# One chunk more between the expert projections and the down projection, and one PSUM bank for down

## The chip, the cores and the metric

The kernel runs on the 8 cores of one Trainium2 chip. Each core takes one sample of the batch (512 tokens of 128 channels) through the whole network, with its own copy of all weights; the cores exchange nothing. The metric is the device time in microseconds (us) of the slowest core, the median of the timed runs.

## The reference, cut to what matters

Two transformer-like layers: attention, a mixture of experts, a state-space layer, and two windowed-attention layers with their feed-forwards. Only the mixture of experts is changed. For 512 tokens `x` (after a layer norm), 8 experts with 352 hidden units each, and the router's two largest probabilities as weights (all other weights are zero):

```
g = einsum('th,eih->tei', x, gate_w)
u = einsum('th,eih->tei', x, up_w)
h = silu(g) * u
y = einsum('tei,ehi,te->th', h, down_w, w_te)      # x + y goes on
```

All experts are computed for all tokens. Everything is float32.

## The kernel before

The program is written by hand, one instruction stream for each engine. A global table of steps sets the order: `run_steps` goes through `s = 0, 1, 2, ...`, and on each engine the instructions of step `s` come ahead of those of step `s + 1`. `due(s, first, n)` hands out item `i` at step `first + 2 i`. So an item's place in its engine's queue is fixed by its first step, and an engine that waits at an item holds up all that stands behind it. Semaphores carry the dependences between engines.

The experts work on half of the tokens at a time (h = 0, then h = 1; 256 tokens), from steps `MOE = [114, 167]`. The 352 hidden units of an expert are cut into chunks of 128, 128 and 96, so a half has 24 chunks (c), and both have 48 (k = 24 h + c). One chunk goes through five engines' instructions, and each is named here once for all that follows:

- **pair k** (TensorE, L987 and L988): gate and up, 256 columns each, into the two halves of bank `ps[k % 2]`. Step MOE + 2c.
- **tanh and copy k** (ScalarE, L706 and L707): tanh(gate/2) into `sil`, up into `up`. Buffers k % 2. Step MOE + 2c.
- **silu k** (VectorE, L1499): (tanh + 1) * gate, reading the bank again, in place in `sil`. Step MOE + 2 + 2c.
- **product k** (GpSimd, L560): `hid[k % 2] = sil * up`. It waits for down k-2, which reads the same `hid`. Step MOE + 2 + 2c.
- **down k** (TensorE, L1000): two matmuls of 128 tokens each, accumulated over the three chunks of an expert in bank 2 or 3 (`2 + ge % 2`, `ge` being the expert's number over both halves). Step MOE + 4 + 2c, so that TensorE's order is pair 2, down 0, pair 3, down 1, ...

After the third chunk VectorE adds the expert's result, times the router's weight, to `x` (the **add**, L1511, two instructions, semaphore `m_added`). Pair k waits for silu k-2 (the bank is free), tanh k for product k-2 (the buffers are free).

Other work stands in the same queues. In h = 0 VectorE also does the end of the first attention for the second half of the tokens (`tail`: L1421 to L1444, then the residual and its normalisation, L1449 and L1348), and TensorE the transposes and projections that belong to it (L942, L949, L956, L963). Ahead of each half TensorE computes the router's logits (L977). At the start of h = 1 GpSimd makes the tables of the rotary embedding (L515 to L518). In h = 1 the state-space layer (`SSM`: L1093, L1099, L1105, L1113 on TensorE; L578, L571 and L572 on GpSimd; L1595 on VectorE) and the projections of the next attention for the first half (`PROJ`: L1245, L1253, L1269, L1279 on TensorE; L1676 to L1697 on VectorE) run between the chunks. After the last add VectorE normalises the second half for the state-space layer, and TensorE waits for that at L1093.

Of the kernel before, what the change touches and what calls it, by code (L numbers as in the profile page):

```python
# [14 lines left out]
ALU = mybir.AluOpType  # L15
ACT = mybir.ActivationFunctionType
# [41 lines left out]
def build(nc, io, out):  # L58
    with ExitStack() as ctx:
# [147 lines left out]

        hid = low[:, 0].rearrange("p (a q) -> p a q", a=2)

        up = wqk[:, 0:2 * TH // P].rearrange("p (a b) c -> p a (b c)", a=2)  # L210
        sil = low[:, 1].rearrange("p (a q) -> p a q", a=2)


        xr = sb("xr", [P, NT, P])
# [237 lines left out]
        def _(pool):  # L452
# [69 lines left out]
            def front(s):  # L522
                for _ in due(s, NORM0):
                    inverse_deviation(0, NT)

                    wait_loaded(pool, "first")
                    pool.wait_ge(rstd_ready[0], 1)
                    G.tensor_scalar(bqk[:, 0:4], bqk[:, 0:4], HD0 ** -0.5, None, ALU.mult).then_inc(scaled, 1)
                    G.tensor_scalar(wqk[:, 0:4], wqk[:, 0:4], HD0 ** -0.5, None, ALU.mult).then_inc(scaled, 1)
                for k in [*due(s, QK - 4, 7), *(k + 7 for k in due(s, PAIRS + 16)), *(k + 8 for k in due(s, PAIRS + 21))]:  # L530
                    turn_tables(k)
                for _ in due(s, PAIRS + 36):

                    need(mark(G.memset(q_bd[0:W, :, :, 1, :], 0.0)))
                    need(mark(G.memset(q_bd[W:P, :, :, 0, :], 0.0)))
                    G.memset(ht[W:P, 0:1], 0.0).then_inc(zeros_ready, 1)
                    pool.wait_ge(zeros_ready, 1)
                for q in quads_due(s, PAIRS + 12):
                    weights_of_block(q)
                for _ in due(s, POOLED + 28):  # L540

                    pool.wait_ge(rem_ready, 1)
                    G.tensor_tensor(gate_rem[:].rearrange("p t (n d) -> p (t n) d", d=HD0),
                                    remote.rearrange("p (n d) -> p n d", d=HD0),
                                    gr[:].unsqueeze(1).to_broadcast([P, NT * NH0, HD0]), ALU.mult).then_inc(gate_ready, 1)
                for _ in due(s, PAIRS + 30):

                    pool.wait_ge(x_loaded, 16)
                    G.tensor_tensor(resid[:], x_in[:], out_b[:].unsqueeze(1).to_broadcast([P, NT, P]),
                                    ALU.add).then_inc(resid_ready, 1)  # L550
                for h in range(NH):
                    for _ in due(s, TAIL[h] + 21):
                        inverse_deviation(1 + h, TT)
                    for c in due(s, MOE[h] + 2, NCH):

                        n, k = E_CHUNKS[c % 3][1], h * NCH + c
                        pool.wait_ge(m_silu, k + 1)
                        if k >= 2:
                            pool.wait_ge(m_down, k - 1)
                        G.tensor_tensor(hid[0:n, k % 2, :], sil[0:n, k % 2, :], up[0:n, k % 2, :],  # L560
                                        ALU.mult).then_inc(m_hid, 1)
                for i in due(s, SSM[0] - 10, 4):

                    if i == 0:
                        wait_loaded(pool, "rear")
                    rope_tables(i)
# [71 lines left out]
        def _(act):  # L638
# [56 lines left out]
            def experts(s, h):  # L695
                for _ in due(s, MOE[h] + 2):

                    act.wait_ge(m_shifted, h + 1)
                    A.activation(rt[:, h, 2], rt[:, h, 1], ACT.Exp).then_inc(m_exp, 1)
                for c in due(s, MOE[h], NCH):  # L700

                    n, k = E_CHUNKS[c % 3][1], h * NCH + c
                    act.wait_ge(m_made, k + 1)
                    if k >= 2:
                        act.wait_ge(m_hid, k - 1)
                    A.activation(sil[0:n, k % 2, :], ps[0:n, k % 2, 0:TH], ACT.Tanh, scale=0.5)  # L706
                    A.copy(up[0:n, k % 2, :], ps[0:n, k % 2, TH:2 * TH]).then_inc(m_tanh, 1)  # L707

            def front(s):
                for _ in due(s, NORM0 + 4):  # L710
# [149 lines left out]
        def _(pe):  # L860
# [105 lines left out]
            def experts(s, h):  # L966
# [13 lines left out]
                for c in due(s, MOE[h], NCH):  # L980

                    lo, n = E_CHUNKS[c % 3]
                    lo += (c // 3) * FI
                    k = h * NCH + c
                    if k >= 2:
                        pe.wait_ge(m_silu, k - 1)
                    T.matmul(ps[0:n, k % 2, 0:TH], gate_w[:, lo:lo + n], xt_h, start=True, stop=True)  # L987
                    T.matmul(ps[0:n, k % 2, TH:2 * TH], up_w[:, lo:lo + n], xt_h, start=True,  # L988
                             stop=True).then_inc(m_made, 1)
                for c in due(s, MOE[h] + 4, NCH):  # L990

                    e, n, k = c // 3, E_CHUNKS[c % 3][1], h * NCH + c
                    ge = h * NE + e
                    pe.wait_ge(m_hid, k + 1)
                    if c == 3 and h == 0:
                        pe.wait_ge(m_shifted, 1)
                    if c % 3 == 0 and ge >= 2:
                        pe.wait_ge(m_added, TT * (ge - 1))
                    for i in range(TT):
                        last = T.matmul(ps[:, 2 + ge % 2, i * P:(i + 1) * P], hid[0:n, k % 2, i * P:(i + 1) * P],  # L1000
                                        down_w[0:n, c, :], start=(c % 3 == 0 and i == 0), stop=(c % 3 == 2),
                                        skip_group_check=True)
                    last.then_inc(m_down, 1)
# [290 lines left out]
        def _(dve):  # L1294
# [199 lines left out]
            def experts(s, h):  # L1494
                for c in due(s, MOE[h] + 2, NCH):

                    n, k = E_CHUNKS[c % 3][1], h * NCH + c
                    dve.wait_ge(m_tanh, k + 1)
                    V.scalar_tensor_tensor(sil[0:n, k % 2, :], sil[0:n, k % 2, :], 1.0, ps[0:n, k % 2, 0:TH], ALU.add,  # L1499
                                           ALU.mult).then_inc(m_silu, 1)  # L1500
                router_weights(s, h)
                for e in range(NE):
                    for _ in due(s, MOE[h] + 6 * e + 12):

                        ge = h * NE + e
                        dve.wait_ge(m_down, 3 * (ge + 1))
                        if ge:
                            dve.wait_ge(m_added, TT * ge)
                        for i in range(TT):
                            t = TT * h + i  # L1510
                            V.scalar_tensor_tensor(x[:, t, :], ps[:, 2 + ge % 2, i * P:(i + 1) * P], w_te[:, t, e:e + 1],  # L1511
                                                   x[:, t, :], ALU.mult, ALU.add).then_inc(m_added, 1)

            def front(s):
# [393 lines left out]
```

## Time and profile before

| what | value |
|---|---|
| time, median of 3 runs | 366.79 us |
| the 3 runs | 361.8, 366.79, 370.5 us |
| the profiled execution | 362.6 us, span of its slowest core 360.8 us |
| spans of the 8 cores in it | 355.2 to 360.8 us |
| TensorE busy on that core | 287.2 us, 80% of the span |
| VectorE, ScalarE, GpSimd busy | 209.4, 156.7, 150.2 us |
| gate and up of the first chunk, last add | from 100.7 us, 195.6 us |

The profile shows one execution on its slowest core (core 2). Times count from the span's start. PE is TensorE's matmul, PEld its weight load, DVE VectorE, ACT ScalarE, POOL GpSimd. The expert stage takes about 95 us of the 361, a little over a quarter. A float32 matmul is two MATMUL instructions in the trace; their starts stand 0.2 us or so apart, and their durations overlap.

### The profile page before, as it was taken

What the parts mean: (1) busy time and instruction counts of PE and PEld (TensorE: products, weight loads), DVE (VectorE), ACT (ScalarE), POOL (GpSimd) and SP (SyncE); (2) the same over time, 40 slices, a digit from 0 to 9 for tenths busy, and PEclk for the clock granted to TensorE, in tenths of its full rate; (3) what the DMA queues carried; (4) which work ended last, traced back from release to release, by engine and by line L of the source; (5) the groups of instructions that cost most, each with busy time, mean ns of one, the idle gap of its engine ahead of it and who ended that gap; (6) DMA issues with size and microseconds to landing.
All of it is one profiled execution on the core that took longest, in us unless ns stands there. A gap on an engine that the chain in (4) does not pass through costs nothing. (4 is left out here: it accounts for less than half of the span.)

```text
span 360.8 us, 5314 instructions; the slowest of 8 cores (355.2 to 360.8 us)
## 1 busy us (share of the span) xinstructions
PE 287.2 (80%) x1745; PEld 200.8 (56%) x1745; DVE 209.4 (58%) x599; ACT 156.7 (43%) x437; POOL 150.2 (42%) x241
## 2 busy tenths in 40 slices
PE   6889888998798897899887885857689697286645
PEld 2334445665487785687566761624368574165533
DVE  2583553558668545645997449917873425982231
ACT  1434143555444442336424832644542844165423
POOL 2895650953524548844443514202420600511320
PEclk9695568899999999899959997678658679679978
DMA  5389940000000000000100002001000001100000
GB/s 117 53 259 329 315 109 1 2 2 0 2 0 4 0 2 1 0 2 0 30 0 3 0 2 58 1 0 32 0 1 2 0 3 32 27 0 16 3 0 15
DMA packets 10700, 12.81 MB, mean 36 GB/s; under 512 B 4464, under 2 KB 8624, under 8 KB 10288
## 3 DMA queue, kind: packets, MB, share of 16 engines
q1 hardware_dynamic: 10672, 12.47, 12.2%
q8 instruction: 14, 0.23, 0.3%
q14 instruction: 14, 0.11, 0.1%
HBM read 10.63 MB, written 0.26 MB: 30 GB/s over the span
## 5 line engine op out<-in xcount | busy, mean ns | idle before, releaser
L560 POOL TENSOR_TENSOR low<-low,wqk 128x256 f32<-128x256 f32 (+1 forms) x48 | 35.2, 736 | 42.6 <-DVE low L1499 38.8
L706 ACT ACTIVATE low<-ps 128x256 f32<-128x256 f32 (+1 forms) x48 | 18.3, 382 | 48.3 <-PE ps L988 43.9
L1000 PEld LDWEIGHTS ps<-down_w,low 128*128 128x128 f32 (+1 forms) x192 | 30.1, 202 | 9.4 <-POOL low L560 6.4
L987 PE MATMUL ps<-xt,gate_w 128*128 128x256 f32 (+1 forms) x96 | 31.5, 411 | 4.7 <-DVE low L1499 4.7
L1000 PE MATMUL ps<-down_w,low 128*128 128x128 f32 (+1 forms) x192 | 31.8, 291 | 3.8 <-POOL low L560 3.7
L483 POOL TENSOR_TENSOR rings<-rings,key_before 128x512 f32<-128x512 f32 x16 | 20.2, 1268 | 31.9 <-ACT rings L671 31.8
L1499 DVE SCALAR_TENSOR_TENSOR low<-low,ps 128x256 f32<-128x256 f32 (+1 forms) x48 | 19.9, 416 | 22.1 <-ACT wqk L707 21.9
L589 POOL TENSOR_TENSOR qr<-rope_a,rope_b 128x512 f32<-128x512 f32 x16 | 20.2, 1266 | 29.9 <-DVE ss L1686 29.9
L662 ACT ACTIVATE rings<-ps,maxes 128x128 f32<-128x128 f32 x64 | 19.9, 365 | 25.2 <-DVE maxes L1379 25.1
L988 PE MATMUL ps<-xt,up_w 128*128 128x256 f32 (+1 forms) x96 | 30.5, 401 | 0.0
L596 POOL TENSOR_TENSOR rings<-rings,wmax 128x512 f32<-128x512 f32 x16 | 16.7, 1051 | 30.8 <-DVE wmax L1719 30.8
L797 ACT ACTIVATE rings<-ps,wmax 128x128 f32<-128x128 f32 x64 | 22.6, 374 | 8.1 <-DVE wmax L1712 8.1
L904 PE MATMUL ps<-any_col,zero_row 128*128 128x512 bf16 x74 | 24.3, 461 | 0.0
L897 PE MATMUL ps<-qk 32*128 32x256 f32 (+1 forms) x64 | 16.7, 358 | 7.7 <-ACT rings L662 7.6
L571 POOL TENSOR_TENSOR veps_r<-mv_r,eps 128x2 f32<-128x2 f32 x8 | 1.6, 195 | 49.1 <-DVE mv_r L1587 49.1
L1269 PE MATMUL ps<-wqkv,ht 128*128 128x512 f32 x32 | 19.3, 689 | 3.0 <-DVE ss L1686 3.0
L897 PEld LDWEIGHTS ps<-qk 32*128 32x128 f32 x64 | 10.5, 216 | 19.3 <-ACT rings L662 15.4
L1676 DVE TENSOR_TENSOR rope_a<-ps,rope_c 128x512 f32<-128x512 f32 x16 | 10.9, 679 | 17.8 <-ACT room L769 17.2
L988 PEld LDWEIGHTS ps<-xt,up_w 128*128 128x128 f32 (+1 forms) x96 | 18.7, 194 | 4.0
L1378 DVE COPY_PREDICATED ps<-take_prev,ps 128x256 f32<-128x256 int32 x24 | 10.3, 428 | 18.2 <-PE ps L897 17.8
L987 PEld LDWEIGHTS ps<-xt,gate_w 128*128 128x128 f32 (+1 forms) x96 | 15.1, 190 | 8.4 <-DVE low L1499 6.2
L1135 PEld LDWEIGHTS ps<-room,q_bd 128*128 128x128 f32 x128 | 18.0, 204 | 1.6 <-issue 1.0
(256 smaller groups left out, 663.9 us busy)
## 6 DMA issues: line engine op xcount, KB each, us to landing
down_w<-in_down_w SPq DMA_DIRECT2D x1, 1536.0 KB, 19.1
wqkv<-in_wqkv SPq DMA_DIRECT2D x2, 768.0 KB, 16.8
vte<-vt SPq DMA_DIRECT2D x12, 128.0 KB, 2.3
gate_w<-in_gate_w SPq DMA_DIRECT2D x1, 1408.0 KB, 12.9
up_w<-in_up_w SPq DMA_DIRECT2D x1, 1408.0 KB, 16.6
w<-in_w SPq DMA_DIRECT2D x2, 341.0 KB, 11.5
wqk<-in_wqk SPq DMA_DIRECT2D x1, 512.0 KB, 4.2
wo<-in_wo SPq DMA_DIRECT2D x2, 256.0 KB, 16.3
```

What stands on the lines that cost most here:

```text
L483: G.tensor_tensor(p_cur[:, q % 2], pt[:, q % 2], key_before[:].unsqueeze(1).to_broadcast([P, 4, P]), ALU.mult).then_inc(a_cur, 1)
L560: G.tensor_tensor(hid[0:n, k % 2, :], sil[0:n, k % 2, :], up[0:n, k % 2, :], ALU.mult).then_inc(m_hid, 1)
L589: G.tensor_tensor(qr[:, u, :], rope_a[u % 2][:], rope_b[u % 2][:], ALU.add).then_inc(d["rot"], 1)
L662: last = A.activation(prob[:, q % 2, first + a], ps[:, 4 + p % 2, a * 2 * P + P:(a + 1) * 2 * P], ACT.Exp, bias=maxes[:, p % 4, a:a + 1])
L797: last = A.activation(probs[:, w % 4, n * P:(n + 1) * P], ps[:, score_bank(j, i), n * P:(n + 1) * P], ACT.Exp, bias=wmax[:, w % 4, n:n + 1 ...
L897: last = T.matmul(ps[:, bank_, o:(a + 1) * 2 * P], qk[slot, t, qb * P:(qb + 1) * P].bitcast(F32R), qk[slot, 4 + t, first:(qb + 1) * P].bit ...
L904: T.matmul(ps[:, bank_, :], zero_row[:], any_col[:].to_broadcast([P, S]), start=True, stop=True)
L987: T.matmul(ps[0:n, k % 2, 0:TH], gate_w[:, lo:lo + n], xt_h, start=True, stop=True)
L988: T.matmul(ps[0:n, k % 2, TH:2 * TH], up_w[:, lo:lo + n], xt_h, start=True, stop=True).then_inc(m_made, 1)
L1000: last = T.matmul(ps[:, 2 + ge % 2, i * P:(i + 1) * P], hid[0:n, k % 2, i * P:(i + 1) * P], down_w[0:n, c, :], start=(c % 3 == 0 and i == ...
L1269: T.matmul(ps[:, 4 + u % 2, :], ht[:, t * P:(t + 1) * P], wqkv[l][:, u // 2, :], start=True, stop=True).then_inc(d["qk_made"], 1)
L1499: V.scalar_tensor_tensor(sil[0:n, k % 2, :], sil[0:n, k % 2, :], 1.0, ps[0:n, k % 2, 0:TH], ALU.add, ALU.mult).then_inc(m_silu, 1)
```

## The change

Gate and up rotate over three banks (`ps[k % 3]`), and `sil` and `up` over three buffers each. The buffers for that are taken from quarters of `wqk`, the query and key weights of the first attention, which are used up by then. Pair k now waits for silu k-3, tanh k for product k-3. Down comes one chunk later in TensorE's order (step MOE + 6 + 2c): pair 3, down 0, pair 4, down 1, ... There is one bank left for down, bank 3, so the first down of an expert waits for the add of the expert before it (`m_added >= TT * ge`; before, of the one before that). The add moves one step ahead (MOE + 6e + 11 for MOE + 6e + 12), so that in VectorE's queue it stands ahead of silu 3e+5, not behind it. `hid` keeps its two buffers, and product k still waits for down k-2. In the first half down 0 also waits for the router's logits to be read from bank 3 (`m_shifted`; before, down 3).

```diff
-        up = wqk[:, 0:2 * TH // P].rearrange("p (a b) c -> p a (b c)", a=2)
-        sil = low[:, 1].rearrange("p (a q) -> p a q", a=2)
+        quarter = [wqk[:, 2 * i:2 * i + 2].rearrange("p b c -> p (b c)") for i in range(4)]
+        up = quarter[0:3]
+        sil = [low[:, 1, 0:TH], low[:, 1, TH:2 * TH], quarter[3]]
...
-                        G.tensor_tensor(hid[0:n, k % 2, :], sil[0:n, k % 2, :], up[0:n, k % 2, :],
+                        G.tensor_tensor(hid[0:n, k % 2, :], sil[k % 3][0:n], up[k % 3][0:n],
                                         ALU.mult).then_inc(m_hid, 1)
...
                     act.wait_ge(m_made, k + 1)
-                    if k >= 2:
-                        act.wait_ge(m_hid, k - 1)
-                    A.activation(sil[0:n, k % 2, :], ps[0:n, k % 2, 0:TH], ACT.Tanh, scale=0.5)
-                    A.copy(up[0:n, k % 2, :], ps[0:n, k % 2, TH:2 * TH]).then_inc(m_tanh, 1)
+                    if k >= 3:
+                        act.wait_ge(m_hid, k - 2)
+                    A.activation(sil[k % 3][0:n], ps[0:n, k % 3, 0:TH], ACT.Tanh, scale=0.5)
+                    A.copy(up[k % 3][0:n], ps[0:n, k % 3, TH:2 * TH]).then_inc(m_tanh, 1)
...
-                    if k >= 2:
-                        pe.wait_ge(m_silu, k - 1)
-                    T.matmul(ps[0:n, k % 2, 0:TH], gate_w[:, lo:lo + n], xt_h, start=True, stop=True)
-                    T.matmul(ps[0:n, k % 2, TH:2 * TH], up_w[:, lo:lo + n], xt_h, start=True,
+                    if k >= 3:
+                        pe.wait_ge(m_silu, k - 2)
+                    T.matmul(ps[0:n, k % 3, 0:TH], gate_w[:, lo:lo + n], xt_h, start=True, stop=True)
+                    T.matmul(ps[0:n, k % 3, TH:2 * TH], up_w[:, lo:lo + n], xt_h, start=True,
                              stop=True).then_inc(m_made, 1)
-                for c in due(s, MOE[h] + 4, NCH):
+                for c in due(s, MOE[h] + 6, NCH):
...
                     pe.wait_ge(m_hid, k + 1)
-                    if c == 3 and h == 0:
+                    if c == 0 and h == 0:
                         pe.wait_ge(m_shifted, 1)
-                    if c % 3 == 0 and ge >= 2:
-                        pe.wait_ge(m_added, TT * (ge - 1))
+                    if c % 3 == 0 and ge:
+                        pe.wait_ge(m_added, TT * ge)
                     for i in range(TT):
-                        last = T.matmul(ps[:, 2 + ge % 2, i * P:(i + 1) * P], hid[0:n, k % 2, i * P:(i + 1) * P],
+                        last = T.matmul(ps[:, 3, i * P:(i + 1) * P], hid[0:n, k % 2, i * P:(i + 1) * P],
                                         down_w[0:n, c, :], start=(c % 3 == 0 and i == 0), stop=(c % 3 == 2),
                                         skip_group_check=True)
...
-                    V.scalar_tensor_tensor(sil[0:n, k % 2, :], sil[0:n, k % 2, :], 1.0, ps[0:n, k % 2, 0:TH], ALU.add,
+                    V.scalar_tensor_tensor(sil[k % 3][0:n], sil[k % 3][0:n], 1.0, ps[0:n, k % 3, 0:TH], ALU.add,
                                            ALU.mult).then_inc(m_silu, 1)
...
-                    for _ in due(s, MOE[h] + 6 * e + 12):
+                    for _ in due(s, MOE[h] + 6 * e + 11):
...
-                            V.scalar_tensor_tensor(x[:, t, :], ps[:, 2 + ge % 2, i * P:(i + 1) * P], w_te[:, t, e:e + 1],
+                            V.scalar_tensor_tensor(x[:, t, :], ps[:, 3, i * P:(i + 1) * P], w_te[:, t, e:e + 1],
                                                    x[:, t, :], ALU.mult, ALU.add).then_inc(m_added, 1)
```

## Rows read from the trace of the kernel before

**Rows 1.** Busy time by engine over the span, from the page.

```profile
PE 287.2 (80%) x1745; PEld 200.8 (56%) x1745; DVE 209.4 (58%) x599; ACT 156.7 (43%) x437; POOL 150.2 (42%) x241
```

**Rows 2.** Timeline, steady chunks of h = 0: start, duration, engine, line, operation, idle before.

```profile
127.93 0.60 PE L987 MATMUL ps<-xt,gate_w 128*96 128x256 f32 x2
...
128.79 0.61 PE L1000 MATMUL ps<-down_w,low 128*128 128x128 f32 x4
...
129.24 0.60 PE L987 MATMUL ps<-xt,gate_w 128*128 128x256 f32 x2
...
129.66 0.42 DVE L1499 SCALAR_TENSOR_TENSOR low<-low,ps 96x256 f32<-96x256 f32 x1 [0.88 <-ACT wqk L707]
...
130.00 0.60 DVE L1511 SCALAR_TENSOR_TENSOR x<-ps,w_te,x 128x128 f32<-128x128 f32 x2
...
130.16 0.72 POOL L560 TENSOR_TENSOR low<-low,wqk 96x256 f32<-96x256 f32 x1 [0.57 <-DVE low L1499]
```

**Rows 3.** Who TensorE waited for, 95 to 200 us: total us, times, longest.

```profile
PE ps L987 <- DVE low L1499: 4.7, 5, 1.8
PE ps L1000 <- POOL low L560: 3.7, 4, 2.2
```

**Rows 4.** Timeline, h = 0, where VectorE does the attention's end.

```profile
107.63 0.45 DVE L1421 COPY loc<-ps 128x288 f32<-128x288 f32 x1
...
109.92 0.70 PE L987 MATMUL ps<-xt,gate_w 128*128 128x256 f32 x2 [0.39 <-DVE low L1499]
...
111.44 0.42 DVE L1438 TENSOR_REDUCE gate_in<-mixed 128x32 f32<-128x256 f32 x1
...
112.24 0.70 PE L987 MATMUL ps<-xt,gate_w 128*128 128x256 f32 x2 [0.68 <-DVE low L1499]
...
115.62 0.43 DVE L1444 TENSOR_TENSOR mixed<-gated_diff,vte 128x256 f32<-128x256 f32 x1
...
116.49 0.64 PE L987 MATMUL ps<-xt,gate_w 128*128 128x256 f32 x2
```

**Rows 5.** Timeline, end of h = 0: pair 23's gate and the router's logits.

```profile
135.79 0.60 PE L987 MATMUL ps<-xt,gate_w 128*96 128x256 f32 x2
...
139.35 0.51 PE L977 MATMUL ps<-router,xt 128*128 128x8 f32 x4
```

**Rows 6.** Timeline, start of h = 1: TensorE's waits and the product that ends one.

```profile
142.02 0.67 PE L987 MATMUL ps<-xt,gate_w 128*96 128x256 f32 x2 [0.33 <-DVE low L1499]
...
144.49 0.77 POOL L560 TENSOR_TENSOR low<-low,wqk 128x256 f32<-128x256 f32 x1
...
145.31 0.71 PE L1000 MATMUL ps<-down_w,low 128*128 128x128 f32 x4 [2.19 <-POOL low L560]
...
153.53 0.71 PE L1000 MATMUL ps<-down_w,low 128*128 128x128 f32 x4 [0.64 <-POOL low L560]
```

**Rows 7.** Windows of 2 us: PE busy (instructions), granted clock, DMA share, GB/s.

```profile
98.00:100.00 2.00, 0.66 (x14) 1.00 0.00 0
...
146.00:148.00 2.00, 1.99 (x7) 0.54 0.00 0
148.00:150.00 2.00, 2.00 (x9) 0.61 0.00 0
```

**Rows 8.** Timeline, h = 1: the second norm of the state-space layer.

```profile
163.89 0.19 POOL L571 TENSOR_TENSOR veps_r<-mv_r,eps 128x2 f32<-128x2 f32 x1
...
166.21 0.38 PE L1245 MATMUL ps<-ident,y 128*128 128x128 f32 x2
```

**Rows 9.** End of h = 1: window (PE, PEld, DVE, ACT, POOL busy; clock), then timeline.

```profile
180.00:185.00 5.00, 3.40 (x10) 2.50 (x11) 4.90 (x14) 0.64 (x2) 2.60 (x3) 0.53 0.00 0
...
193.35 0.40 DVE L1499 SCALAR_TENSOR_TENSOR low<-low,ps 96x256 f32<-96x256 f32 x1
...
194.62 0.71 PE L1000 MATMUL ps<-down_w,low 96*128 96x128 f32 x4
195.37 0.61 DVE L1511 SCALAR_TENSOR_TENSOR x<-ps,w_te,x 128x128 f32<-128x128 f32 x2 [1.09 <-PE ps L1000]
```

## The prediction

> **What bounds the kernel now.** I read the page's busy times first: TensorE leads with 80% of the span [rows 1]. Such a share is a mean over stages, so next came the timeline of the expert stage, the only one that changes. In its steady part a pair starts every 129.24 - 127.93 = 1.31 us, and TensorE's own stream fills that: 0.86 us from the pair's start to the down's, 0.45 us from there to the next pair [rows 2]. There TensorE is the bound, and no buffer can help: no work is taken from it. So the change can give back only the idle time of TensorE that stands outside the steady part, and the list of its waits has it: 4.7 us of pairs waiting for a silu and 3.7 us of downs waiting for a product [rows 3]. That is the upper end of any gain from the waits that the change is about, 8.4 us. Not all of it can go: of the 4.7 us, all but 0.39, 0.68 and 0.33 us (3.3 us) lie between 180 and 185 us, where VectorE is busy for 4.90 of 5 us [rows 4, 6, 9]. There VectorE's own work sets the end, with the clock at about half; TensorE running further ahead shortens nothing.
>
> **Slack in the steady part.** Count from the start of a pair k at 0. Its silu ends at 129.66 + 0.42 - 127.93 = 2.15 us; pair k+2 wants it at 2.62. Its product ends at 130.16 + 0.72 - 127.93 = 2.95; down k wants it at 2 x 1.31 + 0.86 = 3.48 [rows 2]. Both slacks are 0.5 us, so chunks are not slowed now; with one chunk more they become 1.8 us. That is the good side, and it costs no instruction: the counts of all engines stay as they are.
>
> **The new coupling.** With one bank, the first down of expert e+1 waits for the add of expert e, which waits for the last down of e. Between them TensorE has only one pair to do. Last down starts at 0.86 in its slot and lasts 0.61; VectorE sees it 0.04 us later (195.37 against 194.62 + 0.71); the add lasts 0.60; TensorE starts 0.05 us after a releaser (145.31 against 144.49 + 0.77) [rows 2, 6, 9]. Sum 2.16 us, while the next down's place is at 1.31 + 0.86 = 2.17. So with VectorE free at once nothing is lost but the start from a wait, 0.71 for 0.61 us, that is 0.1 us [rows 2, 6]. With VectorE busy, what stands ahead of the add in its queue stops TensorE, where before a whole expert lay between. On VectorE the add now holds up silu 3e+5 by its 0.60 us; pair 3e+8 wants that silu 1.8 us after its old end, so this hides, except where VectorE is full already.
>
> **Half 0, attention's end.** From 107.63 to 111.86 us VectorE works through L1421 to L1438, with one silu among them [rows 4]. Before, that cost TensorE 0.39 and 0.68 us. Now the add of expert 0 stands right behind this block. I replayed TensorE's order with the durations of the rows: pair 6 ends at about 109.8; down 3 needs the add, which starts at 111.8 and ends at 112.4. TensorE idles 2.6 us for 1.07, and pair 7 starts at 112.97 (112.24 before) with one down fewer done. The same happens at L1442 to L1444, which end at 116.05 and stand ahead of the add of expert 1: that add ends at 117.1, where down 6 could have started at 116.4, 0.7 us. Pair 10 starts at 117.9, not at 116.49: **+1.4 us**. For the add of expert 3, behind the residual and its statistics, TensorE's wait is covered by the wait for the normalised rows that it had anyway; but product 13 now waits for down 11, and the small GpSimd steps behind it come 0.2 us later: **+0.2**. Two plain boundaries: **+0.2**.
>
> **End of half 0.** After pair 23 the queue drains. Before, the router's matmul started 139.35 - 135.79 = 3.56 us after pair 23 [rows 5]. Now there is down 20 (ends 1.47), add (ends 2.11), down 21 cold (2.16 to 2.87), product 23, which needs the `hid` of down 21 (2.92 to 3.64), down 23 (from 3.69, its slot 0.55 when started cold), router at 4.25: **+0.7**.
>
> **Half 1, start.** While GpSimd makes rotary tables, down 0 waits 2.19 us for product 0 [rows 6]. Now pair 3 stands ahead of that down and fills 0.86 us of the wait; the later wait of 0.64 us [rows 6] goes, since down and product have 1.3 us more. **-1.5**. (With the 0.33 us wait of pair 2 and a clock that stays up, -1.9; if GpSimd, whose order doesn't change, sets the pace through its steps for the state-space norm, -0.5.) Product k waiting for down k-2 is the new late one: that down is now in the queue behind pair k+1, so a product starts 0.6 us or so later than its silu allows. Nothing on TensorE waits for that in the steady part, but GpSimd's queue does: in h = 1 the norm's L571 stands behind product 11, now ready at 164.6 for 163.89, and L1245 waits through L1595 for it, 166.7 for 166.21, and 0.1 us of a boundary on top [rows 8]: **+0.6**.
>
> **End of half 1.** VectorE leaves the rotary norm at about 193.4; then silu 23 came, and the last add started at 195.37 [rows 9]. Now the add of expert 6 is in silu 23's place, 193.35 to 193.95; down 21 to 194.71; product 23 to 195.48; down 23 to 196.24; last add at 196.28: **+0.9**. The state-space norm of the second half and L1093, where TensorE stands idle, follow that add.
>
> **Sum.** 1.4 + 0.2 + 0.2 + 0.7 - 1.5 + 0.6 + 0.9 = +2.5 us. Against the profiled 362.6 us (span 360.8 and 1.8 around it) this is 365.1; against the median, 366.79, it is 369.3. The three timed runs spread over 8.7 us, so I take the middle of the two, 367. 2% (7.3 us) is about what a measurement of this kernel can tell from no change.
>
> **The rivals.**
> (a) The third bank wins. VectorE gets to the adds in time, because earlier pairs let it run ahead, and the extra waits don't show; what goes is 0.39 + 0.68 + 0.33 + 0.64 + 0.86 = 2.9 us: 359.7, in the median's terms up to 364. Against it speaks the fixed order on VectorE, which puts the attention's block ahead of the add whatever TensorE does. Chance 0.15.
> (b) The bank's emptying lies open at every boundary. 14 boundaries within the halves; where the pair between doesn't cover, each costs 0.04 + 0.60 + 0.05 + 0.1 = 0.8 us: 11 us, 373.8. It decides once VectorE starts an add more than some 0.8 us after its down. For it: other work is between the silus throughout h = 1. Against: the steady sum above leaves just 0.1 us. Chance 0.13. The Trainium skill's page Perfetto Trace Analysis, in its section Matmuls, says that independent matmul groups should rotate through different PSUM banks, so that the emptying of one overlaps the matmuls of the next. By that rule the change is right for gate and up and wrong for down, and this rival is its second half.
> (c) The longer idle time costs clock. After the 2.19 us wait the granted clock fell to 0.54 and 0.61 (near 1.2 of 2.4 GHz) for about 3 us [rows 6, 7], which costs some 1.5 us where TensorE is the bound; after an idle time of 2.2 us ahead of 99.3 it stayed at 1.00 [rows 7]. If the 2.6 us in half 0 bring such a spell, +1.5 to the sum: 366.6. Chance 0.2.
> (d) It doesn't do what it says: `hid` keeps two buffers, so the third bank fills and then waits at the same product; gains and losses cancel, 362.6 give or take 1 us. Against: tanh and silu do run ahead. Chance 0.12.
> The forecast, +1 to +4 us, has 0.4.
>
> **How the numbers follow.** (a), (d), (c) and the forecast lie within 2%; their ends with the spread of the runs reach from 360 to 373. Half of (b) lies beyond that; 374 takes in its middle. Faster by over 2% needs 7.3 of the 8.4 us of waits, most of which VectorE's own work sets: 0.04. Slower by over 2% is (b), and a little of (c): 0.13. Within: 0.83.
>
> **What would show it.** In the new profile: pairs still 1.31 us apart in the steady part; the waits of L987 for L1499 shrunk to those near 180 us, and a new line, L1000 waiting for the add's L1511, with 2 to 3 us near 110 and under 1 us near 117; router 4.2 us after pair 23; the wait for the first product of h = 1 at about 1.4 us; GpSimd's product waiting for L1000 often. The prediction is wrong if adds start well after their downs in the steady part, if the wait at 110 is missing, or if the granted clock over half 0 differs from 1.00.

## The result and the profile after

The changed kernel takes 371.03 us (median of 4 runs, 369.98 to 373.95); the kernel before, with one run more beside them, 364.88 us. The ratio is 1.0223, 95% interval 1.017 to 1.0276, which at 364.88 us is 8.1 us, 6.2 to 10.1. So the change made the kernel slower. The ratio is taken from the runs in the faster of the chip's two states alone (in the slower one a die has a lower granted clock), so it isn't the quotient of the two medians, 1.0169. The forecast was slower too, but by 2.5 us.

In the profiled execution (373.95 us) the span is 372.1 us, 11.3 more than before. Busy time hardly grew, by 1.9 us at most (weight loads; VectorE 1.4), as the page says [rows 1]:

```profile
PE 287.2 (77%) x1745; PEld 202.7 (54%) x1745; DVE 210.8 (57%) x599; ACT 156.8 (42%) x437; POOL 149.4 (40%) x241
```

What grew is waiting. Of the 11.3 us, 6.9 lie in the expert stage (first pair to last add: 94.65 us before, 101.55 on the slowest core), 5.4 behind it, and the stage starts 1.0 earlier. The 5.4 aren't the change's: behind the last add this core needs 170.9 us, the other seven 159.1 to 168.4, and before it was 162.1 to 165.5. I therefore follow the stage. It is the better instrument: before, the eight cores agree in it to 0.25 us.

Start of an instruction, us from the first pair's start, all eight cores of the profiled executions:

```
place (lines of the changed kernel)            before    after          difference   predicted
last transposes of the mixed rows, L950        15.54     18.45..19.92   +2.9..+4.4   +1.4
router's logits of h = 1, L978                 38.62     42.92..44.39   +4.3..+5.8   +2.5
first transposes of y, L1246                   65.5      69.4..70.2     +3.9..+4.7   +1.6
last rotary norm ends, L1698                   92.7..92.9  98.15..98.76 +5.4..+6.0   +1.6
last add, L1512                                94.65     101.55..102.17 +6.9..+7.5   +2.5
```

Lines above 211 carry a number one higher than before: the add is L1512, the down L1001, the silu L1500, the product L561.

**Who waits for whom.** The waits of TensorE, 85 to 210 us, core 3 (total us, times, longest), against [rows 3]:

```profile
PE ps L1001 <- DVE x L1512: 10.3, 5, 6.9
PE ps L1094 <- DVE x_in L1596: 3.3, 2, 2.1
...
PE ps L1001 <- POOL low L561: 3.0, 3, 1.9
PE ps L988 <- DVE low L1500: 0.9, 1, 0.9
```

The waits of pairs for a silu fell from 4.7 us (core 2 of the kernel before) to 0.9; that is what three banks were to do. A new line of 10.3 us took their place: the first down of an expert waits for the add of the expert before. In the same stretch and core GpSimd's products wait for a down, as the prediction expected:

```profile
POOL low L561 <- PE ps L1001: 36.8, 35, 3.1
```

Before, that was 3.3 us in two places on core 2, and 1.1 us in one on core 3.

**The steady part** (timeline, core 3, columns as in [rows 2]):

```profile
132.22 0.60 PE L988 MATMUL ps<-xt,gate_w 128*128 128x256 f32 x2
...
132.42 0.61 DVE L1512 SCALAR_TENSOR_TENSOR x<-ps,w_te,x 128x128 f32<-128x128 f32 x2 [0.66 <-PE ps L1001]
...
133.18 0.68 PE L1001 MATMUL ps<-down_w,low 128*128 128x128 f32 x4
...
133.69 0.60 PE L988 MATMUL ps<-xt,gate_w 128*128 128x256 f32 x2
...
134.00 0.72 POOL L561 TENSOR_TENSOR low<-wqk 96x256 f32<-96x256 f32 x1 [0.76 <-PE ps L1001]
...
135.00 0.59 PE L988 MATMUL ps<-xt,gate_w 128*96 128x256 f32 x2
```

Pairs are 135.00 - 133.69 = 1.31 us apart as before, and 133.69 - 132.22 = 1.47 across an expert's boundary. So a boundary costs 0.16 us where VectorE is free (0.1 was predicted), and the product waits for the down two before it. Fourteen boundaries at 0.16 are 2.2 us, under a third of what is to be explained.

**Half 0, attention's end** (timeline, core 3), against [rows 4]:

```profile
111.68 0.42 DVE L1439 TENSOR_REDUCE gate_in<-mixed 128x32 f32<-128x256 f32 x1
112.02 0.60 DVE L1512 SCALAR_TENSOR_TENSOR x<-ps,w_te,x 128x128 f32<-128x128 f32 x2
...
112.76 0.68 PE L1001 MATMUL ps<-down_w,low 128*128 128x128 f32 x4 [2.09 <-DVE x L1512]
113.28 0.60 PE L988 MATMUL ps<-xt,gate_w 128*128 128x256 f32 x2
```

The add of expert 0 is the first thing behind VectorE's block, and TensorE waits 2.09 us for it (2.69 on core 5; 2.6 was predicted). What the forecast left out is in the windows behind it (us, busy PE, granted clock, DMA share, GB/s), against [rows 7]:

```profile
108.00:110.00 2.00, 2.00 (x15) 1.00 0.00 0
110.00:112.00 2.00, 0.68 (x4) 1.00 0.01 4
112.00:114.00 2.00, 1.24 (x7) 0.96 0.04 8
114.00:116.00 2.00, 2.00 (x8) 0.50 0.00 0
116.00:118.00 2.00, 2.00 (x9) 0.69 0.00 0
118.00:120.00 2.00, 2.00 (x13) 1.00 0.01 4
```

About where this wait ends the granted clock goes to its lower level, 1.2 GHz, on all eight cores: for about 3 us on six, for about 7 us on cores 2 and 7. Cores 0, 3, 4 and 6 have such a spell at the stage's start as well, behind a wait of 2.2 us that the change doesn't touch. At the lower level TensorE does 8 or 9 instructions in 2 us, at 1.00 it does 13 to 15.

**Half 1, the first wait, the rotary block and the end** (timeline, core 3), against [rows 6, 9]:

```profile
149.50 0.71 PE L1001 MATMUL ps<-down_w,low 128*128 128x128 f32 x4 [1.91 <-POOL low L561]
...
191.42 0.61 DVE L1512 SCALAR_TENSOR_TENSOR x<-ps,w_te,x 128x128 f32<-128x128 f32 x2
...
192.17 1.19 PE L1001 MATMUL ps<-down_w,low 128*128 128x128 f32 x4 [6.93 <-DVE x L1512]
...
196.62 0.42 DVE L1500 SCALAR_TENSOR_TENSOR low<-low,ps 128x256 f32<-128x256 f32 x1 [1.02 <-ACT wqk L708]
...
201.24 0.61 DVE L1512 SCALAR_TENSOR_TENSOR x<-ps,w_te,x 128x128 f32<-128x128 f32 x2 [2.14 <-PE ps L1001]
```

Down 18 waits 6.93 us, for the add of expert 5, which stands in VectorE's queue behind the first half of its rotary work. Then the pair behind it runs at half clock, and VectorE, which was the bound here, itself idles 1.02 us for that pair's copy. The second wait, 2.14 us ahead of the last add, was 1.09 before [rows 9].

Behind the first wait of half 1, 1.91 us, only cores 1 and 5 have a spell at half clock. In the kernel before all eight cores had one there, core 2 in [rows 7].

### The profile page after: what moved, and what is told of

Same layout as the page of the kernel before. It is cut to its first block and busy times, and to the rows that moved or that the text cites. A ratio compares the mean times of both kernels' runs of the same rounds, so it can differ in the third digit from the quotient of the medians.

```text
span 372.1 us, 5314 instructions; the slowest of 8 cores (356.0 to 372.1 us)
## 1 busy us (share of the span) xinstructions
PE 287.2 (77%) x1745; PEld 202.7 (54%) x1745; DVE 210.8 (57%) x599; ACT 156.8 (42%) x437; POOL 149.4 (40%) x241
## 5 line engine op out<-in xcount | busy, mean ns | idle before, releaser
L1001 PE MATMUL ps<-down_w,low 128*128 128x128 f32 (+1 forms) x192 | 31.2, 288 | 13.5 <-DVE x L1512 10.3
L1001 PEld LDWEIGHTS ps<-down_w,low 128*128 128x128 f32 (+1 forms) x192 | 28.9, 199 | 20.1 <-issue 12.9
L561 POOL TENSOR_TENSOR low<-low,wqk 128x256 f32<-128x256 f32 x32 | 23.5, 736 | 34.1 <-PE ps L1001 22.6
L988 PE MATMUL ps<-xt,gate_w 128*128 128x256 f32 (+1 forms) x96 | 30.4, 400 | 0.9 <-DVE low L1500 0.9
L707 ACT ACTIVATE low<-ps 128x256 f32<-128x256 f32 x32 | 12.3, 384 | 34.0 <-PE ps L989 30.0
L1500 DVE SCALAR_TENSOR_TENSOR low<-low,ps 128x256 f32<-128x256 f32 x32 | 13.4, 418 | 21.3 <-ACT wqk L708 21.2
L905 PE MATMUL ps<-any_col,zero_row 128*128 128x512 bf16 x74 | 22.8, 439 | 0.0
L1136 PEld LDWEIGHTS ps<-room,q_bd 128*128 128x128 f32 x128 | 21.0, 233 | 1.9 <-issue 1.0
L1379 DVE COPY_PREDICATED ps<-take_prev,ps 128x256 f32<-128x256 int32 x24 | 10.3, 428 | 20.5 <-PE ps L898 20.2
L1136 PE MATMUL ps<-room,q_bd 128*128 128x128 f32 x128 | 20.8, 317 | 0.0
```

Of the source, the lines that this page charges most:

```text
L561: G.tensor_tensor(hid[0:n, k % 2, :], sil[k % 3][0:n], up[k % 3][0:n], ALU.mult).then_inc(m_hid, 1)
L905: T.matmul(ps[:, bank_, :], zero_row[:], any_col[:].to_broadcast([P, S]), start=True, stop=True)
L988: T.matmul(ps[0:n, k % 3, 0:TH], gate_w[:, lo:lo + n], xt_h, start=True, stop=True)
L1001: last = T.matmul(ps[:, 3, i * P:(i + 1) * P], hid[0:n, k % 2, i * P:(i + 1) * P], down_w[0:n, c, :], start=(c % 3 == 0 and i == 0), stop= ...
L1136: last = T.matmul(ps[:, bank_, n * P:(n + 1) * P], q_bd[:, n, w].rearrange("p h q -> p (h q)"), kt[:, n, first:first + P], start=False, st ...
```

## The experiments

Theory 1: the single bank is the cause. It puts whatever VectorE has queued ahead of an add into TensorE's stream. Theory 2: the later place of down is the cause, since `hid` has two buffers and products now wait for downs. Theory 3: part of the loss is granted clock behind the new waits. Rival of all of them: the third bank for gate and up gives something back, and what is seen is a net.

The stage is first pair to last add on the eight cores; the kernel before has 94.65 us. Ratios are to the kernel before.

```
kernel               banks: pairs, down   down, add at      hid  stage us        ratio (95%)
before               2, 2                 +4, +12           2    94.65           1
one_bank             2, 1                 +4, +12           2    124.7..131.2    1.0857 (1.0791..1.0923)
one_bank_add_early   2, 1                 +4, +11           2    111.3..115.8    1.0503 (1.0434..1.0571)
late_two             2, 1                 +6, +11           2    98.8..101.6     1.0104 (1.0011..1.0198)
after                3, 1                 +6, +11           2    101.6..102.2    1.0223 (1.0170..1.0276)
three_not_late       3, 2                 +4, +12           2    94.3..95.9      1.0040 (0.9988..1.0092)
two_banks            3, 2                 +6, +11           2    94.9..96.2      1.0005 (0.9976..1.0035)
add_first            3, 1                 +6, +10           2    98.5..102.0     1.0122 (1.0076..1.0168)
filled               3, 1, more work      +6, +11           2    98.7..101.7     1.0169 (1.0114..1.0225)
two_moved            3, 1                 +6, +11, two not  2    97.6..99.8      none (see there)
hid3                 3, 1                 +6, +11           3    98.6..98.9      1.0153 (1.0076..1.0231)
two_moved_hid3       3, 1                 +6, +11, two not  3    95.4..97.0      1.0122 (1.0028..1.0215)
two_hid3             3, 2                 +6, +11           3    94.0..95.8      0.9973 (0.9943..1.0003)
two_hid3_end         3, 2                 the last two back 3    93.5..95.2      0.9962 (0.9918..1.0006)
```

### Only the single bank (one_bank)

The edit is to the kernel before.

```diff
-if c == 3 and h == 0:
+if c == 0 and h == 0:
...
-if c % 3 == 0 and ge >= 2:
-    pe.wait_ge(m_added, TT * (ge - 1))
+if c % 3 == 0 and ge:
+    pe.wait_ge(m_added, TT * ge)
...
-ps[:, 2 + ge % 2, i * P:(i + 1) * P]
+ps[:, 3, i * P:(i + 1) * P]
```

> The kernel before with one edit: down has bank 3 alone, so the first down of an expert waits for the add before it; gate and up keep two banks, down its old place, the add its old place behind the silu. Theory 1 (one bank brings VectorE's queue into TensorE's): the stage from the first pair to the last add, 94.7 us before and 101.6 to 102.2 after, becomes as long as after or longer, 100 to 105, since down is not later and the add stands one silu further back; time 1.5 to 3% above before. Theory 2 (the later down, with products that wait for it, costs the time, one bank little): 94.7 to 96.5, time within 0.7% of before.

Theory 1 expected too little: 124.7 us on the quickest core, 30 above the kernel before. Waits of TensorE and one boundary (timeline), core 5:

```profile
PE ps L1000 <- DVE x L1511: 35.3, 14, 7.3
```

```profile
130.36 0.60 PE L987 MATMUL ps<-xt,gate_w 128*96 128x256 f32 x2
...
132.27 0.38 DVE L1499 SCALAR_TENSOR_TENSOR low<-low,ps 96x256 f32<-96x256 f32 x1
...
132.57 0.60 DVE L1511 SCALAR_TENSOR_TENSOR x<-ps,w_te,x 128x128 f32<-128x128 f32 x2
...
133.32 0.68 PE L1000 MATMUL ps<-down_w,low 128*128 128x128 f32 x4 [1.94 <-DVE x L1511]
```

All 14 boundaries wait. The down that wants the bank stands directly behind one pair, and the add stands behind that pair's own silu: pair, silu, add, down run one after the other. (Here the wait is 1.94 us, since part of the attention's end also stands ahead of the silu; at seven boundaries of this core it is 1.79.) So a single bank alone is bad at every boundary; in the changed kernel two other edits take most of that back. Rival (b) of the prediction is real for this kernel and not for the changed one.

### The single bank, with the add one step earlier (one_bank_add_early)

The edit is to one_bank.

```diff
-for _ in due(s, MOE[h] + 6 * e + 12):
+for _ in due(s, MOE[h] + 6 * e + 11):
```

> The run with one bank for down in the kernel before, and one more edit: the add stands ahead of silu 3e+5 (MOE + 6e + 11). The stage was 124.7 to 131 us without it. Theory 1 (the chain pair, tanh, copy, silu, add, down lies open at every boundary, 1.9 us each): with the add ahead of the silu only add and down lie open, 0.6 us a boundary, so 14 x 1.3 = 18 us come back: stage 104 to 109 us, time 3 to 4.5% above before. Rival (the bank alone, wherever the add stands): 122 or more.

111.3 us on the quickest core: moving the add ahead of silu 3e+5 gives 13 us back, less than expected. TensorE's waits for the add, core 4 (14 still):

```profile
PE ps L1000 <- DVE x L1511: 21.7, 14, 7.0
```

The add now stands behind silu 3e+4, which ends 2.15 us after its pair's start, while that slot's down, the expert's last, is done at 0.86 + 0.61 = 1.47 [rows 2]. One chunk later that silu is long done when the down is, which fits the next step down in the table.

### The changed kernel with two banks for gate and up (late_two)

```diff
-if k >= 3:
-    pe.wait_ge(m_silu, k - 2)
+if k >= 2:
+    pe.wait_ge(m_silu, k - 1)
...
-ps[0:n, k % 3, ...]
+ps[0:n, k % 2, ...]
```

> The changed kernel with the third bank of gate and up taken away (two banks, as before; sil and up keep three buffers; down late, one bank for down, add early). Theory 1 (the third bank is worth little, since the steady part has 0.5 us of slack with two): stage within 1 us of the changed kernel's 101.6 to 102.2 on cores without further spells at half clock, time within 0.5% of it. Rival (the third bank pays back a good part of what one bank costs): stage 104 or more, time over 0.8% above the changed kernel.

98.8 to 101.6 us, not longer than with the third bank. (98.8 is core 3, the only one whose clock stays at 1.00 throughout half 0.) From one_bank_add_early to here the later down (with the third `sil` and `up`) gave 12 to 14 us; the third bank on top of it gave nothing. Waits of TensorE, core 5:

```profile
PE ps L988 <- DVE low L1500: 5.6, 4, 2.7
PE ps L1001 <- DVE x L1512: 4.6, 5, 1.8
```

The pairs wait for silus again (5.6 us), and the downs for adds less (4.6 for 10.3). The same time, spent one place earlier in the queue: the third bank only lets TensorE run up to the next wall. Whether it costs a little stays open: the intervals of the two ratios overlap.

### Three banks, two for down, and nothing later (three_not_late)

The edit is to two_banks (below).

```diff
-for c in due(s, MOE[h] + 6, NCH):
+for c in due(s, MOE[h] + 4, NCH):
...
-for _ in due(s, MOE[h] + 6 * e + 11):
+for _ in due(s, MOE[h] + 6 * e + 12):
```

> Three banks for gate and up, two banks for down, down and the add in their old places (MOE + 4, MOE + 6e + 12). Theory 1: the waits of pairs for silus outside VectorE's full stretch go (0.39, 0.68 and 0.33 us), those of downs for products stay, nothing else changes: stage 93.3 to 94.7 us against 94.65, time 0.992 to 1.002 of before. Rival (the later down is what makes the third bank of use): 94.65 within 0.2.

Six of eight cores have 94.63 to 94.69 us, the time of before. The pairs' waits for silus, 4.7 us [rows 3], are gone from core 0, and those for products have grown from 3.7:

```profile
PE ps L1006 <- POOL low L564: 10.1, 10, 2.8
```

The Trainium skill's page Perfetto Trace Analysis, in its section Matmuls, says that independent matmul groups should rotate through different PSUM banks, so that emptying one overlaps the next group's matmuls. For down the runs agree: from two banks to one cost 30 us (one_bank). For gate and up, from two banks to three, no run here shows a gain, since two already cover the emptying in the steady part.

### The changed kernel with two banks for down (two_banks)

```diff
+def down_bank(ge):
+    return 3 if ge % 2 == 0 else 4 if ge == NE + 1 else 7
...
-if c % 3 == 0 and ge:
-    pe.wait_ge(m_added, TT * ge)
+if c % 3 == 0 and ge >= 2:
+    pe.wait_ge(m_added, TT * (ge - 1))
+if c % 3 == 0 and ge == NE + 3:
+    pe.wait_ge(x3_ready, 1)
...
-ps[:, 3, i * P:(i + 1) * P]
+ps[:, down_bank(ge), i * P:(i + 1) * P]
```

> The changed kernel with one edit undone: down alternates between two banks again (3, and 7 or once 4, which are free at that time), three banks for gate and up, down one chunk later, add one step earlier as in the change. Theory 1: the waits of L1001 for the add go, the stage returns to 92 to 95 us, time 0.985 to 1.00 of before. Theory 2: the waits of products for downs stay, the stage stays at 98 or more, time 1% or more above before.

This undoes one part only, and the loss is gone: 94.9 to 96.2 us, and a ratio of 1.0005 (10 runs; interval 0.9976 to 1.0035). Banks 4 and 7 are free at these times. The single bank is the main cause, with 5.3 to 7.2 us between the cores' stages. But the rest of the change, with a bank each, is worth nothing either: from the router to y it gains (25.6 to 26.1 us for 26.9 to 27.1), from y to the last add it loses about as much (30.1 to 30.9 for 29.15).

### All adds one step earlier still (add_first)

```diff
-for _ in due(s, MOE[h] + 6 * e + 11):
+for _ in due(s, MOE[h] + 6 * e + 10):
```

> The changed kernel with the add one more step earlier in VectorE's order (MOE + 6e + 10), so that it stands ahead of the attention's blocks and of the rotary norm, not behind them. One bank stays. Theory 1, in the form that the place in VectorE's queue is what costs: the waits of 2.7 us in half 0 and of 6.9 us in half 1 shrink under 1 us each, the clock stays up behind them, the stage is 95 to 97.5 us, time within 1% of before. If the bank as such costs (an emptying in the open at each of 14 boundaries): stage 100 or more, as after. Theory 2: as after, 101 to 102.

98.5 to 102.0 us, so part of the loss goes. The mixed rows' transposes come at 15.42 on four cores (15.54 before): the wait behind the attention's block is gone. But 1.3 us come back at the next transposes, those of the normalised rows (11.35 us later; 10.08 before): now VectorE waits, at an add whose down isn't done, ahead of its own block. From y to the last rotary norm it is 29.3 to 30.0 us, more than the 28.6 to 29.0 of the changed kernel. Moving every add in good part swaps who waits.

### Only two adds moved (two_moved)

```diff
-for _ in due(s, MOE[h] + 6 * e + 11):
+for _ in due(s, MOE[h] + 6 * e + (10 if (h, e) == (0, 0) else 7 if (h, e) == (1, 5) else 11)):
```

> The changed kernel with the places of two of its 16 adds moved forward in VectorE's queue: that of expert 0 in half 0 ahead of the attention's block (MOE + 6e + 10), that of expert 5 in half 1 ahead of the last rotary part (MOE + 6e + 7); their downs are done by then. One bank stays. Theory 1 (place in the queue): the waits of 2.1 to 2.7 and of 6.9 us go, with them the spells at half clock behind them and VectorE's 1.0 us wait for silu 22; stage 96.5 to 98.5 us against 101.6 to 102.2, time 0.8 to 1.4% below the changed kernel's. If the waits only move to the next boundary: 100.5 or more.

97.55 to 97.85 us on six cores: 4 us back from two adds that stood behind the wrong blocks. Waits of TensorE, core 0:

```profile
PE ps L1280 <- DVE qr L1698: 5.4, 1, 5.4
PE ps L1001 <- DVE x L1512: 3.4, 6, 1.0
```

The longest wait for an add fell from 6.9 to 1.0 us; the 5.4 us ahead of the rotary's transposes are VectorE's own work, as the kernel with two banks for down has them too. So most of the 6.93 us was idle time that TensorE has there anyway. Most of the gain is in half 0: the mixed rows' transposes come at 15.97, for 18.45 to 19.61 on the cores of the changed kernel that have no spell at the stage's start. From y to the last add it is 31.3 to 31.6 us for 32.0 to 32.6: what the second moved add gives back ahead of the last norm is in good part lost again behind it. The five whole runs spread over 366.02 to 374.88 us and give no ratio; the stage decides here.

### Other work in TensorE's waits (filled)

```diff
+if c == 3 and h == 0:
+    full_array_work(7, 10)
+if c == 18 and h == 1:
+    full_array_work(7, 28)
 if c % 3 == 0 and ge:
     pe.wait_ge(m_added, TT * ge)
```

It adds 10 and 28 matmuls without use, into a free bank, ahead of the two longest waits.

> The changed kernel with matmuls that compute nothing needed (into bank 7, which is free) put ahead of two waits: 10 ahead of down 3 of half 0, 28 ahead of down 18 of half 1, some 0.2 us each, so that TensorE works while it would wait. The waits end when they ended. Theory 3 (the granted clock that falls after the waits is a part of the loss): the spells at half clock behind both waits go, 1.2 us in half 0 and 1 to 2.5 us behind the wait in half 1; stage 98.5 to 100.5 us against 101.6 to 102.2. Without that part: stage unchanged within 0.5 us, or longer by what the matmuls stand over.

On four cores (3, 4, 6, 7) the transposes come at 17.0. Core 4, timeline and windows as above:

```profile
109.05 2.34 PE L905 MATMUL ps<-any_col,zero_row 128*128 128x512 bf16 x10
...
111.81 0.71 PE L1005 MATMUL ps<-down_w,low 128*128 128x128 f32 x4 [0.42 <-DVE x L1516]
```

```profile
112.00:114.00 2.00, 2.00 (x14) 1.00 0.00 0
114.00:116.00 2.00, 2.00 (x12) 1.00 0.00 0
```

TensorE does nothing useful for as long as before, but the clock stays at 1.00, and the loss at that place is 17.0 - 15.54 = 1.46 us: the predicted 1.4. The other 1.5 to 3 us there are the clock. Theory 3 holds in this place. The four other cores had half clock at the stage's start and are at 18.0 to 18.7, so that such an earlier spell costs 1.0 to 1.7 us; on four cores of the changed kernel it is part of those 1.5 to 3. Behind the wait in half 1 the clock stays at 1.00 too, on all eight cores, and from y to the last add it is 31.5 us for 32.0 to 32.6. So 0.5 to 1.1 us there are the clock, less than the 1 to 2.5 expected. Over the whole kernel the gain is not told apart from none (1.0169 for 1.0223, intervals overlap).

### A third buffer for `hid` (hid3)

```diff
-hid = low[:, 0].rearrange("p (a q) -> p a q", a=2)
+hid = [low[:, 0, 0:TH], low[:, 0, TH:2 * TH], rings[:, 0, 0, 0:2].rearrange("p a b -> p (a b)")]
...
-if k >= 2:
-    pool.wait_ge(m_down, k - 1)
+if k >= 3:
+    pool.wait_ge(m_down, k - 2)
```

> The changed kernel with a third buffer for hid and nothing else: one bank for down stays. Theory 2, in what is left of it: products come 0.6 us earlier, the state-space chain and the two drains gain, stage 99 to 101.3 us. Theory 1: the waits for the add of 2.1 to 2.7 and 6.9 us stay, and time stays over 1% above before.

98.6 to 98.85 us on all eight cores: 3 us less, though the waits for adds are as long as ever (core 3):

```profile
PE ps L1001 <- DVE x L1512: 11.3, 6, 6.9
```

So Theory 2 holds for 3 of the 7 us: products that wait for downs start late behind each stall of TensorE and hand it on to GpSimd's queue. From the mixed rows to the router 23.65 us are needed for 24.47 (before 23.08), from there to y 25.06 for 25.77 to 26.50. All eight cores here have the spells at half clock that cores 1 and 5 of the changed kernel have; against these two the gain is 3.0 to 3.4 us: 0.8 to the router, 1.2 to 1.4 to y, about 1 from y to the last add.

### Both, with a single bank (two_moved_hid3)

The edits of two_moved and hid3 together.

> The changed kernel, one bank for down kept, with both single remedies: the two adds moved forward (stage 97.6 to 97.9 us on the undisturbed cores) and a third buffer for hid (98.6 to 98.9). If place in the queue and the products' wait for hid are separate parts of the 7 us, they add up: 4 and 3 us off 101.6 to 102.2, stage 94.5 to 95.5, time within 0.7% of before with one bank. If they are the same time counted twice: 97 or more.

95.44 to 95.49 us on four cores, 96.7 to 97.0 on the others, which had a spell of half clock early on (transposes of the mixed rows at 17.1 to 17.5 for 15.99). The 4 and the 3 us nearly add up: 6.1 to 6.7 us are gone. With a single bank the stage is then 0.8 us above the kernel before. The whole runs (median 365.95) lie above those of before, with an interval of the ratio from 1.0028 on: a single bank isn't shown to be free.

### Two banks and a third `hid` (two_hid3), and the end put back (two_hid3_end)

Two_banks with hid3's edit; then, in the second,

```diff
-for c in due(s, MOE[h] + 6, NCH):
+for c in [*due(s, MOE[h] + 6, NCH - 6 * h), *(c + 18 for c in due(s, MOE[h] + 40, 6 * h))]:
...
-for _ in due(s, MOE[h] + 6 * e + 11):
+for _ in due(s, MOE[h] + 6 * e + (12 if h and e >= 6 else 11)):
```

> The changed kernel with two banks for down (as in two_banks) and a third buffer for hid, so that product k waits for down k-3. Theory 2, in what is left of it (products held by the later down): the transposes of the state-space norm and the end of half 1 come earlier, stage 93.5 to 95 us against 94.9 to 96.2. If the products' waits cost nothing: as two_banks within 0.3 us.

> Three banks for gate and up, two for down, three buffers for hid (as in two_hid3), and in the last two experts of half 1 down and the add in their old places. two_hid3's stage was 94.0 us on the cores without further spells at half clock, 2.45 us of them from the last rotary norm to the last add; here that is 1.95, so 93.2 to 93.7 us; time 0.990 to 1.000 of before. If the end doesn't set it: 94.0 as in two_hid3.

94.0 us on four cores, then 93.47 on five (others to 95.8 and 95.2). From the last norm to the last add it is 2.45 us with the late places, 1.94 with the old ones (1.93 before). The best stage of all is 1.2 us below the kernel before, a third of a per cent of its time, and both intervals reach past 1 (1.0003, 1.0006): no version is shown to be faster than before.

## Why the prediction was right and wrong

The sign held; the size didn't. +2.5 us were forecast, with +1 to +4 as the forecast's own bounds; 7 came in the stage. That 371.03 us lies in the range of 360 to 374 is in part luck: 374 was put there for rival (b), which didn't occur. Whether the loss is over 2% stays undecided (1.7 to 2.8%). One of the prediction's own signs of being wrong did appear: the granted clock over half 0 was not 1.00. By its own steps:

- **Steady part, right.** 1.31 us a pair; 0.16 us a boundary for 0.1.
- **Half 0, attention's end, mis-sized for the clock.** The working gave +1.4, and with the clock at 1.00 it is +1.46 (filled). It then came out at +2.9 to +4.4, since a wait of 2.1 to 2.7 us brought half clock on all cores. The prediction had this as rival (c) at a chance of 0.2, because one wait of 2.2 us in the trace of before left the clock at 1.00 [rows 7]. One row had too much weight: behind the same wait (2.2 us, ahead of the first pair) four of eight cores of the changed kernel fell to half clock, of the kernel before none. And (c) allowed 1.5 us once. That is what cores 1 and 5 show, with one spell of about 3 us; cores 2 and 7, with 7 us, lost 2.6, and the other four have the earlier spell in their 2.4 to 2.9.
- **To the router, a little short.** 0.2 + 0.2 + 0.7 = 1.1 predicted, 1.4 measured (24.47 for 23.08 us); the router starts 4.42 us after pair 23, where 4.25 was predicted.
- **Half 1 to y, near in sum, with help from the clock.** -1.5 + 0.6 = -0.9; measured -0.4 and -0.6 on the two cores with a spell at half clock as before, -1.1 on the six without. The first down waits 1.91 us, not 1.4, and the late products cost 1.2 to 1.4 us (hid3 against those two cores), where the term for GpSimd had 0.6.
- **"There VectorE's own work sets the end; TensorE running further ahead shortens nothing": failed.** It was used only for the gain that can't come. The add of expert 5 had a place in that same queue, and I never asked which down waits for it: 6.93 us, then half clock, then VectorE itself idle for 1.02 us. Zero was predicted from y to the last rotary norm; +1.3 to +1.8 came, and moving that one add away leaves +0.4 (two_moved: 27.6 us, 28.56 after, 27.22 before). But that add isn't the whole of it: from y to the last add the change costs 2.8 to 3.5 us, and 2.2 to 2.5 with the add moved. Of these 2.8 to 3.5 the clock has 0.5 to 1.1 (filled) and late products about 1 (hid3); the later places cost 0.9 to 1.8 there even with two banks. How the parts share the loss isn't separated further.
- **End of half 1, too small.** 0.9 predicted, 1.5 to 1.7 measured. The later places of down and add have 0.5 of it: in the kernel with two banks and a third `hid` it is 2.45 us with them and 1.94 without. A third `hid` alone takes away 0.3 to 0.8 (hid3), the clock 0.4 to 0.6 (filled).
- **The sum took each place by itself.** `hid`'s two buffers were priced at the places where a product was seen to be late. Behind every stall they are late once more, which three terms (0.7, 0.6, 0.9) had too small: hid3 gives back 0.8, 1.2 to 1.4 and about 1 us in the three stretches, 3 in all.
- **Rival (a)** is out: three_not_late and late_two give the third bank nothing. Its waits went to the product, as **rival (d)** has it. **Rival (b)** is what one_bank is, and what the later down and the earlier add prevent. **Rival (c)** occurred.

What stays open: why some cores fall to half clock behind a wait of 2.2 us and others don't, and hence 1 to 3 us of the spread between cores; how the loss from y to the last add is shared; and the 5.4 us behind the stage on the slowest core in one execution.

## What to carry to other kernels

If a buffer goes from two to one, list for each of its hand-overs what stands in the emptying engine's queue ahead of the emptying, over the whole program and not only at the stalls already seen: that block moves into the filling engine's stream. A further buffer on one link of a chain moves the waiting to the next two-deep link, so look for that one first. And price a new wait like the ones here (2.1 to 2.7 us) with a spell of half clock behind it, unless several rows, not one, speak against it.

## What the runs showed of the chip

A wait of the same length didn't always have the same result for the clock: 2.2 us ahead of the first pair, half clock on four of eight cores in one kernel and on none in the other, though TensorE's instructions up to there are the same. Over all fourteen kernels here it is between none and six of the eight cores, and none in hid3, which has the single bank too; so the four are not shown to be the change's doing.

Small VectorE instructions stood still beside GpSimd's. L1652 works on 128x16 values; its median over 8 executions on core 3 is 0.40 us, its shortest 0.175. VectorE and GpSimd, timeline of the changed kernel, core 3:

```profile
179.88 0.75 POOL L561 TENSOR_TENSOR low<-wqk 96x256 f32<-96x256 f32 x1 [0.69 <-PE ps L1001]
...
180.08 1.81 DVE L1652 TENSOR_SCALAR nw<-nw 128x16 int32<-128x16 int32 x1
...
180.59 1.27 POOL L590 TENSOR_TENSOR qr<-rope_a,rope_b 128x512 f32<-128x512 f32 x1
...
189.17 1.25 POOL L590 TENSOR_TENSOR qr<-rope_a,rope_b 128x512 f32<-128x512 f32 x1
189.27 1.18 DVE L1652 TENSOR_SCALAR nw<-nw 128x16 int32<-128x16 int32 x1
```

Both times the small one ends 0.03 us after the large one (181.89 and 181.86; 190.45 and 190.42). The first began 0.5 us ahead of the large one, while a product (L561) was running, and stood still through both. The Trainium skill's page SBUF — State Buffer, in its section Who interferes with whom, tells of a port pair that VectorE and GpSimd share as an exclusive lock, held for a whole instruction; these two ends agree with it, and no run here separates it from other causes.
